# Causal attention: score rows of one head over 96 partitions in a ring of four single banks instead of two heads side by side in two double banks

**Profile.** How to read it: one execution, slowest core, us unless ns; L and a number is a source line. 1 busy time by engine, 2 the same in 40 slices (tenths; PEclk the granted TensorE clock), 3 DMA queues, 4 the chain that set the end, 5 groups by cost and what they waited for, 6 DMA issues and landing times. The chain is left out here.

```text
span 1301.9 us, 22236 instructions
## 1 busy us (share of the span) xinstructions
PE 899.0 (69%) x5995; PEld 482.3 (37%) x6043; DVE 813.7 (63%) x1809; ACT 651.2 (50%) x1357; POOL 271.0 (21%) x348
## 2 busy tenths in 40 slices
PE   5536899899989999987133039932577999824990
PEld 3311222222222222222133039931335676622880
DVE  6649577667767777760586114438628999787127
ACT  2320677666756776777011015521357999721441
POOL 3450222222212222222143630035000000022001
PEclk9775899999999999999565569975787999956995
DMA  9332021211121211000812112221040000000002
GB/s 227 125 119 88 13 65 60 66 45 61 62 67 40 65 58 54 22 18 29 243 51 61 60 46 59 60 55 41 0 151 11 15 14 12 1 2 0 1 1 65
DMA packets 55227, 72.76 MB, mean 56 GB/s; under 512 B 9953, under 2 KB 38241, under 8 KB 54497
## 3 DMA queue, kind: packets, MB, share of 16 engines
q1 hardware_dynamic: 53088, 67.45, 16.8%
q0 software_dynamic: 2048, 4.20, 1.1%
HBM read 41.08 MB, written 24.38 MB: 50 GB/s over the span
## 5 line engine op out<-in xcount | busy, mean ns | idle before, releaser
L610 DVE TENSOR_REDUCE p_block_max<-p_sq 128x8 f32<-128x1024 f32 x288 | 340.2, 1220 | 139.6 <-PE p_sq L537 139.6
L644 ACT ACTIVATE p_probs<-p_st 128x512 f32<-128x512 f32 (+3 forms) x768 | 324.9, 502 | 133.9 <-PE p_st L511 101.8
L511 PE MATMUL p_st<-q_operands,k_operands 128*128 128x512 bf16 (+3 forms) x721 | 189.1, 332 | 36.0 <-DMA q_operands<-p_max_parts 15.0
L562 PE MATMUL p_o_ps<-p_probs,v_with_ones 128*32 128x512 f32 (+3 forms) x1536 | 166.7, 507 | 2.8 <-issue 2.8
L511 PEld LDWEIGHTS p_st<-q_operands,k_operands 128*128 128x128 bf16 x768 | 61.5, 97 | 223.9 <-ACT p_probs L644 168.3
L705 POOL TENSOR_SCALAR_AFFINE_SELECT p_probs<-p_probs 128x512 f32<-128x512 f32 x128 | 81.2, 634 | 177.7 <-ACT p_probs L644 173.9
L537 PE MATMUL p_sq<-k_operands,q_operands 64*128 64x128 bf16 (+3 forms) x1152 | 109.9, 290 | 11.3 <-DVE p_block_max L610 10.5
L1171 ACT ACTIVATE p_hT<-p_h_ps,ln_b 128x128 f32<-128x128 f32 x160 | 45.6, 368 | 108.3 <-PE p_h_ps L1131 108.3
L1464 PE MATMUL p_y_ps<-VP,p_pT 128*128 (+1 forms) x512 | 67.7, 287 | 10.4 <-ACT p_pT L1508 4.9
L1464 PEld LDWEIGHTS p_y_ps<-VP,p_pT 128*128 128x128 f32 x512 | 61.7, 197 | 33.7 <-ACT p_pT L1508 27.9
L1493 ACT ACTIVATE p_band_signs<-p_s_ps 128x1024 bf16<-128x1024 f32 x64 | 72.9, 1368 | 0.0
(11 more groups left out here) (204 smaller groups left out, 1468.3 us busy)
## 6 DMA issues: line engine op xcount, KB each, us to landing
heads_out<-p_o_sb SPq DMA_DIRECT2D x32, 256.0 KB, 2.1
q_operands<-q_parts SPq DMA_DIRECT2D x64, 96.0 KB
k_operands<-k_parts SPq DMA_DIRECT2D x64, 96.0 KB
w_all<-in_w SPq DMA_DIRECT2D x2, 2048.0 KB, 16.0
f_w<-in_f_w SPq DMA_DIRECT2D x2, 2048.0 KB, 10.0
q_parts<-p_split SPq DMA_DIRECT2D x4, 768.0 KB, 3.5
k_parts<-p_split SPq DMA_DIRECT2D x4, 768.0 KB, 3.5
sorted_in<-p_zeros SPq DMA_DIRECT2D x1, 2560.0 KB, 10.5
```

The lines of the kernel that those rows point to most:

```text
L511: pe.matmul(st[(GH * s + h) % 3][:, 0:w], K4[:, g, h, kb * P:(kb + 1) * P], Q4[:, g, h, q0:q0 + w], start=True, stop=True).then_inc(s_st, 1)
L562: mm = pe.matmul(o_ps[32 * j:32 * j + 32, q0 - c * 512:512], Vone[:, g % 2, kb, j, :], PT[:, s % 3, j, 0:w], start=(kb == 0), stop=(kb == ...
L610: dve.tensor_reduce(heads[:, :, slot:slot + 3 * step + 1:step], sq[u % 2][:, :, :].rearrange("p h (k c) -> p h k c", c=P), AX.X, ALU.max). ...
L644: act.activation(PT[:, s % 3, h, 0:w], st[(GH * s + h) % 3][:, 0:w], ACT.Exp, scale=SCALE).then_inc(s_exp, 1)
```

**Starting point.**

| what | value |
|---|---|
| time, median of 3 runs (lowest to highest) | 1305.72 us (1304.22 to 1306.18) |
| profiled execution: its time, its span | 1303.62 us, 1301.9 us |
| TensorE matmuls busy, over the span | 899.0 us (69%) |
| VectorE busy | 813.7 us (63%) |
| ScalarE busy | 651.2 us (50%) |
| GpSimd busy | 271.0 us (21%) |
| reductions of the score rows (L610), 288 | 340.2 us busy |
| exponentials (L644), 768 | 324.9 us busy |
| granted TensorE clock, mean of the execution | 0.847 of full speed |

**Computes.**

```python
B, S, E = x.shape                      # 4, 1024, 128
HEADS, HEAD_DIM = 16, 8
q = q * cos + rotate_half(q) * sin
k = k * cos + rotate_half(k) * sin
scores = jnp.einsum('bhqd,bhkd->bhqk', q, k) * HEAD_DIM ** (-0.5)
scores = jnp.where(causal, -jnp.inf, scores)      # causal: the keys after the query
attn = jax.nn.softmax(scores, axis=-1)
out = jnp.einsum('bhqk,bhkd->bhqd', attn, v)
...
return out @ Wo.T
```

**Modification.** Operands of all four heads now lie at the same partitions (0 to 71, maxima rows 96 to 98, zeros elsewhere from 72), so a group is loaded with 6 transfers instead of 16, and its maxima rows with 3 instead of 6. The score rows of one head are one product over partitions 0 to 95 into one bank of 512 columns; four banks are taken in turn, and a step makes three of them, one after each of the first three score products. VectorE reduces each bank by itself. The transpose of the maxima goes into a bank of the ring behind the last score product of step 6, and waits for an earlier reduction than before; the wait for the negation stands ahead of the next step's first bank.

```diff
-LOADS = [(0, 0, 0, 3), (24, 1, 0, 3), (48, 2, 0, 2), (64, 2, 2, 3)], [(64, 0, 0, 3), (88, 1, 0, 3), (112, 2, 0, 2), (56, 2, 2, 3)]
...
 def load_operands(sp, io, keep, b, g):
...
+    for i in range(3):
+        for dst, src, parts in ((keep["Q4"], io["q_parts"], [i, i, i]), (keep["K4"], io["k_parts"], [0, 1, 2])):
+            src = src[parts[0]:parts[0] + 1] if parts[0] == parts[2] else src
+            src = src[:, bass.ds(b, 1), rows, :].rearrange("j b (d h) s -> d (j b) (h s)", h=GH).broadcast_to([HD, 3, GH * S])
+            sp.dma_start(dst[24 * i:24 * i + 24, g, :, :].rearrange("p h s -> p (h s)"), src
+                         ).then_inc(keep["operands_loaded"][g], 16)
...
-OPS = 16 * 16
+OPS = 6 * 16
...
+ST_RING, MAX_RING = 3, 4
...
-def max_pairs(step):
-    return [3 * (step // 2) + 2] if step % 2 else [3 * (step // 2), 3 * (step // 2) + 1]
...
-        sq = [m.ps(f"sq{i}", [P, 2, 512]) for i in range(2)]
+        sq = [m.ps(f"sq{i}", [P, 512]) for i in range(MAX_RING)]
...
-                    for half, row in enumerate(MAX_ROW):
-                        heads = slice(2 * half, 2 * half + 2)
-                        sp.dma_start(Q4[row + i:row + i + 1, buf, heads, :].rearrange("a h (t q) -> a (h t) q", q=P),
-                                     max_parts[2 * TB * half:2 * TB * (half + 1), i, :]).then_inc(s_row, 16)
+                    sp.dma_start(Q4[96 + i:97 + i, buf, :, :].rearrange("a h (t q) -> a (h t) q", q=P),
+                                 max_parts[:, i, :]).then_inc(s_row, 16)
...
-            def maxima(b, i, last=False, turned=None):
+            def maxima(b, i, j, last=False):
...
-                    if diagonal:
-                        for half in range(2):
-                            pe.matmul(bank[:, half, :].rearrange("p (k c) -> p k c", c=P), ident_bf[:, :],
-                                      tri[:, :].unsqueeze(1).broadcast_to([P, 4, P]), start=True, stop=False)
...
-                        for half in range(2):
-                            rows = slice(64 * half, 64 * half + 64)
-                            mm = pe.matmul(bank[:, half, at * P:(at + w) * P], Q4[rows, g, 2 * half + h, qb * P:(qb + 1) * P],
-                                           K4[rows, g, 2 * half + h, kb * P:(kb + w) * P],
-                                           start=(r == 0 and not diagonal), stop=(r == len(runs) - 1))
...
+                pe.wait_ge(s_max, NBANKS * (b * G + g) + u + 1)
+                if diagonal:
+                    pe.matmul(bank[:, :].rearrange("p (k c) -> p k c", c=P), ident_bf[:, :],
+                              tri[:, :].unsqueeze(1).broadcast_to([P, 4, P]), start=True, stop=False)
+                at = 0
+                for r, (qb, kb, w) in enumerate(runs):
+                    mm = pe.matmul(bank[:, at * P:(at + w) * P], Q4[0:96, g, h, qb * P:(qb + 1) * P],
+                                   K4[0:96, g, h, kb * P:(kb + w) * P], start=(r == 0 and not diagonal),
+                                   stop=(r == len(runs) - 1))
+                    at += w
+                mm.then_inc(s_sq, 1)
+
+            def transpose_max(n, par, b, i):
+
                 pe.wait_ge(s_cmb, 3 * (n + 1))
+                pe.wait_ge(s_max, NBANKS * (b * G + i // NS) + 3 * (i % NS) + 1)
...
-                    for h in range(GH - 1):
+                    for h in range(GH):
                         scores(b, i + ST_LEAD, h, last)
-                    maxima(b, i + MAX_LEAD, last, turned=(n if more and s == TURN + 1 else None))
+                        if h < 3:
+                            if more and s == TURN + 1 and h == 0:
+                                pe.wait_ge(s_neg, b * G + g + 2)
+                            maxima(b, i + MAX_LEAD, h, last)
                     if more and s == TURN:
...
-                        transpose_max(n, (g + 1) % 2)
-                    scores(b, i + ST_LEAD, GH - 1, last)
+                        transpose_max(b * G + g + 1, (g + 1) % 2, b, min(i + MAX_LEAD + 1, NB if last else 2 * NB))
                     pv(b, i)
...
-                    dve.tensor_reduce(heads[:, :, slot:slot + 3 * step + 1:step],
-                                      sq[u % 2][:, :, :].rearrange("p h (k c) -> p h k c", c=P), AX.X, ALU.max).then_inc(s_max, 1)
+                    dve.tensor_reduce(slots[:, g % 2, u // len(MAX_BANKS), :, :, :].rearrange("p i k s -> p (i k s)")[:, slot:slot + 3 * step + 1:step],
+                                      sq[u % MAX_RING][:, :].rearrange("p (k c) -> p k c", c=P), AX.X, ALU.max).then_inc(s_max, 1)
...
-                        if h == GH - 2 and s == TURN and not (last and g == G - 1):
-                            negate(b * G + g + 1)
+                    if s == TURN and not (last and g == G - 1):
+                        negate(b * G + g + 1)
```

More of the change, by code:

```diff
@@ L98, in pairs @@
     body(B // 2 - 1, True)
-LOADS = [(0, 0, 0, 3), (24, 1, 0, 3), (48, 2, 0, 2), (64, 2, 2, 3)], [(64, 0, 0, 3), (88, 1, 0, 3), (112, 2, 0, 2), (56, 2, 2, 3)]
-PADS = slice(72, P), slice(0, 56)
-MAX_ROW = 96, 0
 def load_operands(sp, io, keep, b, g):
     rows = slice(32 * g, 32 * g + 32)
-    for half, loads in enumerate(LOADS):
-        heads = slice(2 * half, 2 * half + 2)
[L114 to L119, removed]
-OPS = 16 * 16
+    for i in range(3):
[5 more added lines that the diff above has]
+OPS = 6 * 16
 def project_heads(nc, io, keep):
@@ L172, in _ @@
                     sp.dma_start(rope[:, :, :], io["rope"]).then_inc(s_w, 16)
-            sp.wait_ge(s_c, 8)
+            sp.wait_ge(s_c, 7)
             for w, dst in enumerate((Q4, K4)):
-                for h in range(GH):
-                    rows = PADS[h // 2]
-                    sp.dma_start(dst[rows, :, h, :], pads[rows, w, :].unsqueeze(1).broadcast_to([P - 9 * HD, G, S])).then_inc(s_pad, 16)
+                sp.dma_start(dst[9 * HD:P, :, :, :].rearrange("p g h s -> p (g h) s"),
+                             pads[9 * HD:P, w, :].unsqueeze(1).broadcast_to([P - 9 * HD, H, S])).then_inc(s_pad, 16)
             for h in range(2):
@@ L193, in _ @@
             pairs(sp, body)
-            sp.wait_ge(s_pad, 128)
+            sp.wait_ge(s_pad, 32)
             for h in range(2):
@@ L213, in _ @@
             done(pool.memset(pads[:, :, :].bitcast(F32), 0.0), 6)
[L214 to L219, removed]
+            done(pool.memset(pads[96:99, 1, :], 1.0), 7)
+            done(pool.memset(Vone[:, 0, :, :, :], 0.0), 8)
+            done(pool.memset(Vone[:, 1, :, :, :], 0.0), 9)
+            done(pool.memset(Vone[:, :, :, :, HD:HD + 1], 1.0), 10)
             with pool.Fori(0, B // 2) as p:
@@ L375 @@
              + [([(4 + j, 4, j), (4 - j, 0, 4 - j)], 16 * j + 8 - j, 1) for j in range(1, 4)])
-NPAIRS = 2 * len(MAX_BANKS)
-def max_pairs(step):
-    return [3 * (step // 2) + 2] if step % 2 else [3 * (step // 2), 3 * (step // 2) + 1]
-assert NPAIRS == sum(len(max_pairs(s)) for s in range(NS)) and MAX_LEAD % 2 == 0
+NBANKS = GH * len(MAX_BANKS)
+assert NBANKS == 3 * NS
 def span(step):
@@ L425, in causal_attention @@
         sums, inv_sums = (m.sb(n, [2 * H * 2, S // 2]) for n in ("sums", "inv_sums"))
-        st = [m.ps(f"st{i}", [P, 512]) for i in range(3)]
-        sq = [m.ps(f"sq{i}", [P, 2, 512]) for i in range(2)]
+        st = [m.ps(f"st{i}", [P, 512]) for i in range(ST_RING)]
+        sq = [m.ps(f"sq{i}", [P, 512]) for i in range(MAX_RING)]
         o_ps = m.ps("o_ps", [P, 512])
-        mt = sq[1][0:GH * TB, 0, 0:P]
+        mt = sq[3 * (TURN + MAX_LEAD + 1) % MAX_RING][0:GH * TB, 0:P]
         s_ops = keep["operands_loaded"]
@@ L507, in scores @@
                 if s == 0 and h == 0:
-                    pe.wait_ge(s_row, 96 * (b * G + g + 1))
+                    pe.wait_ge(s_row, 48 * (b * G + g + 1))
                 u = GH * ((b * G + g) * NS + s) + h
                 pe.wait_ge(s_exp, u + 1)
-                pe.matmul(st[(GH * s + h) % 3][:, 0:w], K4[:, g, h, kb * P:(kb + 1) * P], Q4[:, g, h, q0:q0 + w],
+                pe.matmul(st[(GH * s + h) % ST_RING][:, 0:w], K4[:, g, h, kb * P:(kb + 1) * P], Q4[:, g, h, q0:q0 + w],
                           start=True, stop=True).then_inc(s_st, 1)
-            def maxima(b, i, last=False, turned=None):
+            def maxima(b, i, j, last=False):
@@ L516, in maxima @@
                 if last and i >= NB:
                     return
-                g = i // NS % G
+                g, u = i // NS % G, 3 * (i % NS) + j
                 b = b + i // NB
[L520 to L528, removed]
-                    if diagonal:
-                        for half in range(2):
-                            pe.matmul(bank[:, half, :].rearrange("p (k c) -> p k c", c=P), ident_bf[:, :],
-                                      tri[:, :].unsqueeze(1).broadcast_to([P, 4, P]), start=True, stop=False)
-                    at = 0
-                    for r, (qb, kb, w) in enumerate(runs):
-                        for half in range(2):
```

(64 more changed lines are left out.)

**Estimate beforehand.** TensorE was taken to bound the kernel, busy 384 of 429 us. Per group 3.84 - 3.2 - 1.6 - 0.5 = about -1.5 us, over 14.3 groups -21 us: 1284 us, range 1264 to 1312.

**After the run.** The kernel now needs 1.5% less time.

| what | before | after |
|---|---|---|
| time, median of 4 runs each | 1305.44 us | 1285.96 us (1283.0 to 1287.65) |
| ratio to before, 95% interval | | 0.9849 (0.9829 to 0.9869) |
| span of the profiled execution | 1301.9 us | 1284.6 us |
| products with the values: start of the first to start of the last unbroken run | 135.61 to 614.96 us | 135.67 to 595.14 us |

The kernel became 19.5 us faster. The loop's first product with the values starts at the same time in both traces and the last run of them 19.8 us earlier, so the whole gain lies in the loop over the groups; the six loads bought nothing ahead of it.

The account below looks back on a forecast made before the run.

Parts of the forecast that it names:

- Each head's score rows stream alone: On TensorE, score rows no longer run as two half-array products side by side: 9216 columns more a group, 3.84 us added.
- crossings between 64 and 128 rows that go away: On TensorE, each change between 128-row and 64-row products costs about 0.10 us; some 30 a group go, 3.2 us saved.
- the way to a slower kernel: On TensorE, 96-row products still pay the crossing, six a step: about 6 us a group more, near 1392 us; slower 0.21.
- The turn and the stores: Turn waits only for older banks (1.2 us a group), three row stores replace six (0.9); 1.6 of 2.1 counted.
- Interleaving gives ScalarE time: Scores interleaved with maxima in a step give ScalarE time too, perhaps 0.5 us a group saved.
- VectorE stays hidden: VectorE's 36 reductions of 512, 0.68 us each, take 25.2 us a group with the combining, under 29, in a ring of four.
- Fewer loads matter little: The group loads run beside the loop, so fewer of them matter little; no size given.

**Why the prediction was right, and where a term was off.**

The main cause of the 19.5 us is the shorter way of the row maxima to the scores of the next group, not the 96-row products. With the late transpose and negation (the turn), the six row stores and the old order of the score-row banks all put back, and the 96-row products, the ring of four banks and the six loads kept, the kernel took 1312.0 us, some 6 more than before; with these three parts as changed it took 1286.0. Of these 26 us the stores are the largest: six stores put back alone cost 16.5 us, the old turn alone 8.7, the old order alone 3.2 (not told apart from nothing). Put back singly they make 28.4, together 26.0, so they overlap little. In the kernel before, with three of the six stores left out and the products unchanged, the time fell by 10 us.

In the kernel before the way is seen in three places. TensorE's transpose waited for a reduction, six issues on SyncE's queue took 3.74 us, and the scores then waited for the last store:

```profile
308.20 0.28 PE L545 MATMUL p_sq<-ident,p_rowmax 128*32 128x128 f32 x1 [1.19 <-DVE p_block_max L610]
...
311.39 3.74 SPq L463 DMA_DIRECT2D q_operands<-p_max_parts  x6
```

```profile
314.76 0.85 PE L562 MATMUL p_o_ps<-p_probs,v_with_ones 128*32 128x384 f32 x8
316.59 0.59 PE L511 MATMUL p_st<-q_operands,k_operands 128*128 128x512 bf16 x2 [0.97 <-DMA q_operands<-p_max_parts]
```

Point by point, what was forecast and what the runs showed:

- *Each head's score rows stream alone, 3.84 us more a group, against crossings between 64 and 128 rows that go away, 3.2 us.* The price and the sign held; the count was a little off. Net +0.6 us a group or 9 us in all was forecast, and what was left with the other parts put back cost some 6. But the trace of the kernel before has 28 crossings in a group, not the some 30 counted: two in each of ten steps and four in each of the two that hold two diagonal pairs. At 0.104 us they are 2.9 us, and the same sum then gives +0.9 a group, 13 us in all (an estimate). The 6 us do not measure this exchange alone: in that kernel the scores still waited less for the stores than before (9.3 against 14.6 us from 146 to 600 us) and the transpose less for VectorE (13.4 against 16.5). The price of a crossing was the pivot. With the score-row products cut from 96 to 64 rows, six crossings in each step, the kernel took 1393.3 us in its one execution, which is 0.104 us a crossing; for 96-row products that pay the crossing six times a step, the way to a slower kernel, 1392 had been forecast. The Trainium skill, TensorEngine Tiling (Array Packing), section Tiling Modes, says that changing the tiling mode drains TensorE; the trace agrees, with 0.10 us more between starts at each change between 64 and 128 rows and none between 96 and 128.
- *The turn and the stores give 2.1 us a group as waits, of which 1.6 stay.* The size held: the two, with the order, measured 26 us over 15 groups, 1.7 us. The split was off: the stores count more than their 0.9 (1.1 when put back into the kernel after), the turn less than its 1.2 (0.6), because its price depends on how early VectorE gets the banks of that step: with the banks of a step made together as well, the turn cost 1.1 us again. The waits named by the trace were the right ones.
- *Interleaving gives ScalarE time, perhaps 0.5 us a group.* This step failed in size: with the three banks together again the kernel took 1289.1 us, 0.2 us a group at most, and its interval overlaps that of the kernel after. In a step of full width the fourth score product now starts six products, 1.3 us, after the first, longer than the first exponential takes (0.6 us), in either order.
- *VectorE stays hidden with 36 reductions of 0.68 us.* It held: 685 ns each, 89 us of waiting for TensorE left.
- *Fewer loads matter little.* It held as far as the traces show: the loop starts at 135.6 or 135.7 us in both, and no product waits for a load in either; no run put the loads alone back.

The sum, 21 us, came near the 19.5 measured in part by luck: for the turn, the stores and the order 2.1 us a group had been counted, 30 us in all, where 26 were measured, and for the rest a cost of 9 where some 6 were left, so the two misses offset each other in part.

**What to carry to other kernels.**

A small chain that runs once a group (here transpose, negate, split, store) can hold back a saturated engine, and every issue on its way counts: compare the end of the last issue with the moment at which the consumer asks, and pack the transfers before touching the big products. Two narrow products side by side among full-height ones are not free: count the crossings from starts in the timeline and set them against the streaming saved. When a change does several things, put each back by itself and then all together; the large and visible part of this one (96 rows, single banks) lost a little, with the ring and the loads, while the small parts won.

**What the runs showed of the hardware that was not expected.**

A step of full width before, with one pair of score-row banks, takes 2.40 us from one product with the values to the next (302.26 to 304.66 us). Near the end of the same trace, where no score rows are left, it takes 2.46, so the pair was free. The timeline there shows why: TensorE stands idle for the first exponential, whose bank the fourth score product needs.

```profile
603.96 1.07 PE L562 MATMUL p_o_ps<-p_probs,v_with_ones 128*32 128x512 f32 x8
...
604.96 0.82 PE L511 MATMUL p_st<-q_operands,k_operands 128*128 128x512 bf16 x3
605.44 2.06 ACT L644 ACTIVATE p_probs<-p_st 128x512 f32<-128x512 f32 x4 [0.39 <-PE p_st L511]
...
606.10 0.39 PE L511 MATMUL p_st<-q_operands,k_operands 128*128 128x512 bf16 x1 [0.32 <-ACT p_probs L644]
...
606.42 1.07 PE L562 MATMUL p_o_ps<-p_probs,v_with_ones 128*32 128x512 f32 x8
```

The other surprise is in the issues: a store of 8 KB took SyncE's queue the same 0.6 us (1.84 for three) as one of 4 KB (3.75 for six), and landed in about the same time (1.8 and 1.7 us), so in these kernels the number of transfers, not their size, set the end.
